# Packing sparse edge tiles in two hops, and fetching by the edge list in part of the neighbour sum of a graph network

**Profiler page.** How to read it: one execution, slowest core, us unless ns; L and a number is a source line. 1 busy time by engine, 2 the same in 40 slices (tenths; PEclk the granted TensorE clock), 3 DMA queues, 4 the chain that set the end, 5 groups by cost and what they waited for, 6 DMA issues and landing times.

```text
span 3847.5 us, 87984 instructions
## 1 busy us (share of the span) xinstructions
PE 3299.3 (86%) x21251; PEld 2918.7 (76%) x21251; DVE 3084.9 (80%) x9086; ACT 1706.5 (44%) x3731; POOL 1261.5 (33%) x1197
## 2 busy tenths in 40 slices
PE   4565688888888878888888879999999869989989
PEld 3334478888788867877877869999999748878877
DVE  5899988888888899999999987777777555548766
ACT  3100033333333344444444456666666435547656
POOL 1113366666667656666666620000000010001000
PEclk9788899999999989999999989999999979999999
DMA  4100055555455545555555510000000002233213
GB/s 122 34 1 2 2 145 145 140 143 145 132 145 146 136 129 152 146 146 146 144 145 151 145 48 2 1 1 1 1 1 1 23 7 93 92 124 103 95 59 123
DMA packets 191903, 338.08 MB, mean 88 GB/s; under 512 B 32932, under 2 KB 130108, under 8 KB 191612
## 3 DMA queue, kind: packets, MB, share of 16 engines
q1 hardware_dynamic: 139868, 193.92, 16.9%
q0 software_dynamic: 51744, 141.36, 13.9%
HBM read 283.55 MB, written 51.62 MB: 87 GB/s over the span
## 4 chain that ended last, share of the span: by engine, by line
PE 59%; DVE 21%; issue 8%; DMA 7%; ACT 2%; DVEq 2%; POOL 1%; POOLq 0%; SPq 0%; ACTq 0%
PE ps L1973 15%; PE ps L1895 9%; PE ps L1916 7%; DMA work<-far_table,work 6%; PE ps L1946 5%; PE ps L1948 5%; PE ps L1947 5%; PE ps L1961 4%; DVE sum_b_h L1311 3%; PE ps L1908 3%; DVE work_r L1414 2%; PE ps L1909 2%; PE ps L2087 2%; DVE work L1406 1%; DVE sum_b L1275 1%
## 5 line engine op out<-in xcount | busy, mean ns | idle before, releaser
L807 POOL DMA_INDIRECT work<-far_table,work x1078 | 1121.7, 1041 | 636.6 <-PE ps L1916 384.5
L934 ACT ACTIVATE work_r<-ps,edge_buf 128x256 fp32r<-128x256 f32 x1372 | 650.0, 474 | 1030.4 <-PE ps L1895 1004.7
L1895 PE MATMUL ps<-big_r,work_r 128*128 128x256 f32 x5292 | 1063.1, 323 | 26.0 <-DVE work_r L1384 25.3
L1895 PEld LDWEIGHTS ps<-big_r,work_r 128*128 128x128 f32 x5292 | 809.6, 192 | 98.2 <-issue 28.5
L1916 PE MATMUL ps<-work 128*128 128x256 f32 x2156 | 670.4, 393 | 92.1 <-DMA work<-far_table,work 76.6
L1973 PE MATMUL ps<-work_r,big_r 128*128 128x256 f32 x4900 | 739.7, 303 | 0.0
L1973 PEld LDWEIGHTS ps<-work_r,big_r 128*128 128x128 f32 x4900 | 677.1, 194 | 0.2 <-ACT work_r L1016 0.2
L1414 DVE SCALAR_TENSOR_TENSOR work_r<-ps,edge_buf,work_r 128x256 fp32r<-128x256 f32 x1372 | 654.1, 477 | 10.3 <-ACT work_r L934 3.6
L1016 ACT CAST work_r<-ps 128x256 fp32r<-128x256 f32 x1225 | 456.1, 372 | 296.7 <-PE ps L1961 295.2
L1908 PE MATMUL ps<-work_r 128*128 128x256 f32 x1372 | 406.0, 296 | 112.4 <-DVE work_r L1414 112.2
L1569 DVE TENSOR_SCALAR work_h<-iota,edge_buf 128x128 bf16<-128x128 bf16 x1225 | 311.1, 254 | 185.1 <-PE ps L1961 132.3
(11 more groups left out here) (186 smaller groups left out, 4119.6 us busy)
## 6 DMA issues: line engine op xcount, KB each, us to landing
work<-dst_rows SPq DMA_DIRECT2D x196, 256.0 KB
work<-dst_rows SPq DMA_DIRECT2D x196, 192.0 KB
z_dram<-sum_b SPq DMA_DIRECT2D x24, 964.0 KB, 4.1
sum_b<-z_dram SPq DMA_DIRECT2D x24, 964.0 KB, 5.4
work<-far_table,work POOLq DMA_INDIRECT x1078
far_table<-sum_b SPq DMA_DIRECT2D x50, 128.0 KB, 2.6
w<-x SPq DMA_DIRECT2D x49, 128.0 KB, 2.3
x_dram<-w_hi SPq DMA_DIRECT2D x49, 128.0 KB
```

Of the source, the lines that this page charges most:

```text
L807: pool.indirect_dma_start(fetched[s], None, far_table[h], bass.IndirectOffsetOnAxis(row_i[q % 2][:, m:m + 1], 0)).then_inc(rows_in[s], 16)
L934: act.activation(msgs[s][:, 0:D], bank(s, D), ACT.Copy, scale=column(w_tab, BY_PE[p], k, q)).then_inc(hi_made, 1)
L1895: mm = pe.matmul(bank(s, D), pick[g % 2][b][:, j * P:(j + 1) * P], halves_r[:, 2 * J + b, x, :], start=(b, x) == of[0], stop=(b, x) == of[-1])
```

**Old kernel.**

| what | before |
|---|---|
| measured time, median of 3 (lowest to highest) | 3856.2 us (3852.78 to 3865.36) |
| profiled execution's own time, its span | 3849.02 us, 3847.5 us |
| TensorE matmul busy | 3299.3 us (86%), x21251 |
| VectorE busy | 3084.9 us (80%), x9086 |
| ScalarE busy | 1706.5 us (44%), x3731 |
| GpSimd busy | 1261.5 us (33%), x1197 |
| selector of a fetched tile in the hops (L1406, VectorE) | x1078, mean 353 ns |
| matmul with a fetched tile (L1916) | x2156, 670.4 us; 76.6 us of idle time before them ended by the fetch |
| gathering matmul (L1895) | x5292, 1063.1 us |
| matmul of the sum with counts (L1973), building of counts (L1961) | x4900, 739.7 us; x1225, 346.9 us |

**Reference program.**

```python
N, D, E = 6250, 256, 106250          # nodes, features, edges (sorted by dst; 6250 of them loops)
# layer 0: two weighted hops over the edges (row = src, col = dst)
h = relu(layernorm(x))
support = h @ weight
h1 = segment_sum(edge_val[:, None] * support[dst], src, N)
h2 = segment_sum(edge_val[:, None] * h1[dst], src, N)
x = x + relu(hop_w[0] * h1 + hop_w[1] * h2 + h)
# layer 1: one unweighted sum over the edges (from src to dst), then a perceptron
h = relu(layernorm(x))
h = (1 + eps) * h + segment_sum(h[src], dst, N)
# four matmuls, 256 -> 512 -> 1024 -> 512 -> 256, with batch norm and elu between
```

**Modification.** Two things change. In the hops, spans 0 to 13 no longer have tiles of their own: within a block, the edges at the same place of their cells are packed in order of span into ten tiles that GpSimd fetches, and the 11 spans 14 to 24 are gathered by TensorE. For that, a pass ahead of the ranking counts the edges of each cell, ranks go on from a running base modulo 128, and `pack` makes the tables of the ten tiles once. In the unweighted sum, spans 0 to 11 are computed from the edge list: 36 tiles a span, rows fetched from a stored copy of the table, split into halves and added by a selector, with four matmuls a tile. They go interleaved with the other 13 spans. The low half of W1 is split by GpSimd after the fetches and no longer before.

```diff
-BY_DMA = [J for J in range(1, NJ, 2) if J != 11]
-BY_PE = [J for J in range(NJ) if J not in BY_DMA]
-NP, NQ = len(BY_PE), len(BY_DMA)
-GROUP_AT = (0, 4, 8, 11, 14)
+PACKED, NQ = 14, 10
+BY_PE = list(range(PACKED, NJ))
+NP = len(BY_PE)
+GROUP_AT = (0, 3, 6, 9, 11)
+LISTED = 12
+STEPS = NJ - LISTED
+HALVED = 3
...
+            def fetch_listed(k, q):
...
+                for t in range(BT):
+                    n = HALVES_BEFORE + listed_before(k, q) + t
+                    if not (is_first(k, q) and t < RING):
+                        pool.wait_ge(lo_made, n - RING + 1)
+                    pool.sem_inc(opened, 1)
+                    pool.indirect_dma_start(list_rows[t % RING], None, far_table[2],
+                                            bass.IndirectOffsetOnAxis(by_list[q][:, t, 0:1], 0)).then_inc(rows_in[t % RING], 16)
...
+            def listed_hi(k, q, t):
+                n = listed_before(k, q) + t
+                act.wait_ge(rows_in[t % RING], listed_count(k, q, t))
+                if not (is_first(k, q) and t < HALVED):
+                    act.wait_ge(fetched_mm, FETCHES_BEFORE + n - HALVED + 1)
+                act.copy(list_halves[t % HALVED][:, 0:D], list_rows[t % RING]).then_inc(hi_made, 1)
...
+            for t in range(BT):
+                if t >= HOTS:
+                    dve.wait_ge(counted, t - HOTS + 1)
+                compare_keys(t, PACKED)
...
+            def pack():
...
+                for m in range(NQ):
+                    from_ = slice(m * NT, NK)
+                    for of, to, some in ((packed, packed_f, chosen[0]), (w_, fetch_w, chosen[1])):
+                        chain(dve.scalar_tensor_tensor(out=some[:, from_], in0=nth[:, from_], scalar=float(m + 1), in1=of[:, from_],
+                                                       op0=ALU.is_equal, op1=ALU.mult))
+                        chain(dve.tensor_reduce(span(to, m), some[:, from_].rearrange("p (j b) -> p b j", b=NT), AX_X, ALU.add))
...
+            def listed_put(k, q, t):
...
+                dve.tensor_scalar(list_put[t % HALVED], iota[:, :], list_dst[q][:, t:t + 1], None, ALU.is_equal).then_inc(put_w_made, 1)
...
+            def listed_lo(k, q, t):
...
+                dve.tensor_tensor(halves_[:, D:TWO], list_rows[t % RING], halves_[:, 0:D].bitcast(F32), ALU.subtract).then_inc(lo_made, 1)
...
             def hop_block(h, k, q):
-                for J in range(NJ):
-                    if J in BY_PE:
-                        p = BY_PE.index(J)
-                        gather(h, k, q, p + AHEAD)
-                        add_up(h, k, q, p)
-                    else:
-                        add_fetched(h, k, q, BY_DMA.index(J))
+                for p in range(NP):
+                    gather(h, k, q, p + AHEAD)
+                    add_up(h, k, q, p)
+                    if p < NQ:
+                        add_fetched(h, k, q, p)
...
-            def gin_span(k, q):
+            def gin_step(k, q):
+                n = 2 * k + q
+                last = is_past(k, q, STEPS - 1)
                 for i in range(NT):
                     build(k, q, i + 2)
-                    if i == NT - 1:
-                        add_own(k, q)
+                    if not is_past(k, q, LISTED):
+                        for t in listed_at(i):
+                            apply_listed(k, q, t)
...
                     apply(k, q, i)
```

More of the change, by code:

```diff
@@ L68 @@
 assert NT % QUAD == 1 and NJ == 2 * (NT // 4) + 1 and NT % GRING == 0
+assert STEPS % 2 == 1 and STEPS == LISTED + 1 and BT % RING == 0 and BT % HALVED == 0
 assert NP == GROUP_AT[-1] and QUAD * NP % RING == 0 and QUAD * NQ % RING == 0 and GROUPS % 2 == 0
@@ L99, in over_quads, with over_steps @@
     step(NT // QUAD, 0)
+def over_steps(eng, step):
+    for q in range(2):
+        step(0, q)
+    with eng.Fori(1, STEPS // 2 - 1) as k:
+        for q in range(2):
+            step(k, q)
+    for n in range(STEPS - 3, STEPS):
+        step(n // 2, n % 2)
 def next_block(k, q):
@@ L252, in gnn @@
         dst_turned = [w1_hi_all[:, 400 + k * P:400 + (k + 1) * P] for k in range(2)]
-        not_before, before_big, minus_big = [w1_hi_h[:, 1400 + k * P:1400 + (k + 1) * P] for k in range(3)]
+        not_before, before_big, minus_big, ones_h, ident_h = [w1_hi_h[:, 1400 + k * P:1400 + (k + 1) * P] for k in range(5)]
+        base_h = sum_h[:, 4000:4000 + NJ * KEYS]
+        base_f = sum_b[:, 2800:2800 + (PACKED + 1) * KEYS].rearrange("p (j a) -> p j a", a=KEYS)
+        base_i = sum_b[:, 3600:3600 + PACKED * KEYS].bitcast(I32)
+        NK = PACKED * NT
+        filled, upto, nth, packed, packed_f = [sum_b[:, k * NK:(k + 1) * NK] for k in range(5)]
+        chosen = [sum_b[:, k * NK:(k + 1) * NK] for k in (5, 6)]
+        packed_i = [sum_b[:, k * NK:k * NK + NQ * NT].bitcast(I32) for k in (7, 8, 9)]
+        assert NQ <= PACKED and 2 * 2800 >= 4000 + NJ * KEYS and 2800 + (PACKED + 1) * KEYS <= 3600
         GW = GROUP * P
@@ L269, in gnn @@
         fetched = [words(work, D) for _ in range(RING)]
-        row_no = words(work, NQ * NT).rearrange("p (m b) -> p m b", b=NT)
+        row_no, fetch_src, fetch_w = [words(work, NQ * NT) for _ in range(3)]
         row_i = [words(work, NQ).bitcast(I32) for _ in range(2)]
@@ L285, in gnn @@
         count = [words(work_r, SPAN) for _ in range(GRING)]
+        by_list = [words(work, 3 * BT).bitcast(I32).rearrange("p (t c) -> p t c", c=3) for _ in range(2)]
+        list_dst = [words(work, BT) for _ in range(2)]
+        list_rows = [words(work, D) for _ in range(RING)]
+        list_halves = [words(work_r, TWO) for _ in range(HALVED)]
+        list_put = [words(work_r, SPAN) for _ in range(HALVED)]
         own_rows = words(work, TWO).rearrange("p (b d) -> p b d", d=D)
         own = words(work, TWO).rearrange("p (b d) -> p b d", d=D)
+        assert at[0] <= 8 * CW
         at = [0]
@@ L401, in gnn @@
         hot_made = sem("hot_made")
+        counted = sem("counted")
+        based = sem("based")
         rank_mm = sem("rank_mm")
@@ L452, in gnn @@
         own_added = sem("own_added")
+        list_in = [sem(f"list_in{k}") for k in range(2)]
+        list_numbered = sem("list_numbered")
+        nr_stored = sem("nr_stored")
         span_kept = sem("span_kept")
@@ L558, in bc_count, with listed_before, listed_count, listed_at @@
             return 16 * (GROUPS // 2) * QUAD * k + 16 * ((h * NT + q) * (GROUPS // 2) + g // 2 + 1)
+        HALVES_BEFORE, FETCHES_BEFORE = 2 * NP * NT, 2 * NQ * NT
+        def listed_before(k, q):
+            return 2 * BT * k + BT * q
+        def listed_count(k, q, t):
+            s = t % RING
+            before_ = 2 * len(range(s, NT * NQ, RING))
+            return 32 * (BT // RING) * k + 16 * (before_ + (BT // RING) * q + t // RING + 1)
+        def listed_at(i):
+            return range(-(-i * BT // NT), -(-(i + 1) * BT // NT))
         def column(of, J, k, q):
@@ L639, in hop2_block, with list_step @@
                     store_x1(*last_block(k, q))
+                if is_block(*last_block(*last_block(k, q))):
+                    store_nr(*last_block(*last_block(k, q)))
+            def list_step(k, q):
+                if is_past(k, q, LISTED):
+                    return
+                n = 2 * k + q
+                if not (isinstance(n, int) and n < 2):
+                    sp.wait_ge(fetched_mm, FETCHES_BEFORE + listed_before(k, q) - BT)
+                first = 0 if isinstance(n, int) and n == 0 else sp.value_load(starts_i[0:1, bass.ds(n - 1, 1)], min_val=0, max_val=E)
+                sp.dma_start(by_list[q], edges[bass.ds(first, SLAB), :].rearrange("(p t) c -> p t c", p=P)).then_inc(list_in[q], 16)
             sp.wait_ge(moved_mm, NJ)
@@ L666, in _ @@
             sp.dma_start(w1_sb, W1.rearrange("(k p) m -> p k m", p=P)).then_inc(weights_in, 16)
+            with sp.If(near):
+                over_steps(sp, list_step)
+            with sp.Else():
+                sp.wait_ge(nr_made, NT)
             sp.wait_ge(summed, 1)
@@ L758, in _ @@
             pool.memset(minus_big, -BIG).then_inc(consts_made, 1)
-            pool.wait_ge(consts_made, 10)
+            pool.memset(ones_h, 1.0).then_inc(consts_made, 1)
+            pool.wait_ge(consts_made, 11)
+            pool.affine_select(out=ident_h, in_=ones_h, compare_op=ALU.is_equal, fill=0.0, base=0,
+                               pattern=[[-1, P]], channel_multiplier=1).then_inc(consts_made, 1)
             pool.affine_select(out=before_big, in_=before[:, :], compare_op=ALU.not_equal, fill=BIG, base=0,
@@ L849, in _ @@
                     pool.wait_ge(far_added, b + 1)
+            for k in range(K1):
+                split_low(w1_sb, w1_split, k, k)
             pool.wait_ge(summed, 1)
@@ L945, in rows_of_block @@
                     at_least(act, fetched_mm, fetches_before(h, k, q) - NQ)
-                act.copy(row_i[q % 2].unsqueeze(2), row_no[:, :, bass.ds(b, 1)]).then_inc(row_i_made, 1)
```

(161 more changed lines are left out.)

127 lines of the change are left out of this document (70 added, 57 removed).

**Estimate beforehand.** It took VectorE and TensorE, both nearly full, to bound the hops, and TensorE the sum, with VectorE becoming as full; 3856 - 280 (hops) - 80 (sum) + 70 (added work) = 3566 us, predicted as 3570, between 3485 and 3670 with 80%.

**Outcome.** The changed kernel takes 4204.77 us (median of 4 runs, 4194.48 to 4209.72) where the kernel before takes 3854.49 us on the same chip: a ratio of 1.09, with a 95% interval of 1.087 to 1.093. It is slower.

The account below looks back on a forecast made before the run.

Parts of the forecast that it names:

- The step that failed: Unweighted sum: 5109 matmuls take 611 us for 756, VectorE becomes as full as TensorE; 675 us taken.
- three engines handing over each tile: Unweighted sum: handovers named beside VectorE as full as TensorE, in taking 675 us over 611 us of matmuls.
- the 80 forecast: Unweighted sum: a gain of 80 us, at 675 us.
- The way to slower that was named: Four fetch slots pace hops (16.3 us a block) and sum (2.4 us a tile, 1037 us): 4040 us; slower 0.04.
- The chance of 0.04 for slower: Whole kernel: 0.04 slower, against 0.94 faster by over 0.3% and 0.02 within 0.3%.
- the 280 forecast: Both hops: 98 blocks at 15.1 us each, from 18.0, give back 280 us.
- the estimate said 15.1: Hops: 15.1 us a block expected, as TensorE's and VectorE's work both shrink by a sixth to a fifth.
- the 18.0 that the forecast started from: Hops before the change: 490 tiles fetched in 800 us, 11 a block, so 18.0 us a block.
- The added work ahead of the hops: Ahead of the hops: counting pass about 28 us and packing about 42 us, 70 us added.

**Why the prediction was wrong.**

**The main cause of the slowdown is a ring of handovers in the unweighted sum, made by the order of VectorE's program.** Each block's selectors stood behind the fetched tile's selector and subtraction; the subtraction waited for ScalarE's high half, that for the copy of the current count, and the next count for the selectors. So most blocks that carried a fetched tile cost a round through three engines, with TensorE idle for part of it (1.11 us in the round of 1.88 us that was followed). The sum took 2.03 us a block and 1216 us in all, against 759 us before. With the selectors made three blocks earlier, and all else as in the changed kernel, a block takes 1.02 us, the sum 653 us and the kernel 3634.7 us instead of 4204.8; that is 0.946 of the kernel before. The edit frees the selectors from two waits at once, the one for the high half (272 us in 1000) and the one for TensorE to free the buffers of an earlier fetched tile (215 us); which of them would do it alone was not tried, nor were more such buffers than three. The Trainium skill's "PSUM — Partial Sum Buffer", section "Engine vs sequencer instructions", says that the queues of ScalarE, VectorE and GpSimd are strictly first in, first out; the trace agrees, as VectorE sat idle 0.83 us ahead of a subtraction at 2715.14 us while the selectors that TensorE wanted stood behind it and ran from 2715.49 us on.

**The step that failed** is the one that priced the sum by busy time: 5109 matmuls at 0.120 us, VectorE about as full, 675 us. It took the dearest engine as the bound and added a little for "three engines handing over each tile", but did not follow the order in which one engine's instructions wait. The sum's work itself was well sized: without the ring it took 653 us. The whole kernel then took 3634.7 us, inside the range of 3485 to 3670 that was forecast, though with two misses that partly cancel: the sum gave 106 us for the 80 forecast, the hops 174 for 280.

**TensorE's clock fell with the waits.** In 1000 us of the changed sum TensorE was idle 311 us, and its mean granted clock was 0.84, between its levels of 1.2 and 2.4 GHz. Four matmuls with counts took 1.05 us at 2708.52 us, in a stretch (2707.30 to 2709.60 us) at a granted clock of 0.51, and 0.72 us at 2714.16 us, in one (2714.10 to 2714.90 us) at 0.96. The 4068 matmuls of the 1000 us took 689 us, 0.169 each, where the sum before had 0.120; at that rate they would take 487 us. So of each 1000 us some 311 are idle time and 202 longer matmuls. Of the 202, about 110 would be the clock's by its mean (an estimate: 0.16 of 689); the rest was not taken apart, and part of it is that a matmul which starts after a wait shows its whole length, 0.28 us for a count. Both the idle time and the longer matmuls went with the reordering, where two stretches of 100 us showed a clock of 0.97 and 0.98. No run changed the clock alone. The Trainium skill's "TensorE: Matmul & The Clock Gate", Part 1, states that the array runs at 1.2 GHz when idle and at 2.4 GHz when kept busy; the granted clock here went the same way, 0.84 with the gaps and 0.97 to 0.98 with most of them gone.

**The way to slower that was named came near in size, by luck, and had the wrong cause.** It said that the four fetch slots would pace the sum at 2.4 us a tile, 1037 us. The trace has 361 fetches in 1000 us, 2.77 us a tile. But with the 432 fetches left out, a store of one column in place of each, the sum took 1222 us and the kernel 4202 us, in one run: GpSimd waited for the ring like everyone else. The chance of 0.04 for slower was too low for a stage in which the programs of five engines were rewoven and only the work in each was added up.

**The hops gave 166 us of the 280 forecast.** The first one takes 15.1 us a block (741 us from its first gather to the split of its rows at 1290.9), where the estimate said 15.1, in part by luck: the kernel before had 17.6 us there, not the 18.0 that the forecast started from, which were read from a stretch that also holds the split of the rows between the hops (14 us on VectorE). So the first hop gave 122 us for 140. The second hop gave 44 us. There the broadcast of the last group of destinations was issued behind the load of the next x, which waits for VectorE to close the last block; in the block that was followed the broadcast, 3.6 us long, came 1.6 us too late. From 1500 to 2100 us such waits came to 51.6 us, and to 1.3 us in the kernel before, which had the same order; that less work now lies between the closing and the pick that needs the broadcast, with 11 spans instead of 14, fits but was not tested. With the load moved behind the broadcast the second hop took 797 us instead of 857, and the kernel 4142.3 us; the other 36 us that the second hop lacks stay open.

**The added work ahead of the hops was right:** 64 us for 70. And the first part of the change alone, with the old sum, took 3746.6 us, 0.976 of the kernel before, within 0.2% of what the stages of the two traces add up to (3854 + 64 - 166 = 3752).

**What to carry to other kernels.**

When an in-order engine gets a second kind of work woven into its loop, write down for one iteration what each instruction waits for, across all engines, and see whether the last one is needed by the first of the next iteration: such a ring costs its whole latency each time that it closes, however idle the engines are. Work that others wait for and that itself needs nothing goes some iterations ahead of instructions that wait. In a profile the sign is that no engine is full and that each waits for another one of the ring; a shift of the order alone, without any change of the work, tests it.

**What the runs showed of the hardware that was not expected.**

Leaving out 432 indirect fetches of 128 rows each changed the time of the sum by half a per cent (1216 us, and 1222 us in one run without them), so as long as the ring set the pace the fetches' traffic beside the running engines cost nothing that can be seen. A broadcast of two rows of 128 destinations to all partitions took 3.6 us until VectorE could use it in the second hop, with the fetches running beside it, while a store of a block in the hops lands in 2.6 us by the page.
